# Probability sums added by POOL, keys projected through the score banks, and a reordered top-k stage, in a decoder on one core

### Which function is being tuned?

```python
# third block, 16 heads of 8 channels, per sequence
q, k, v = heads(x @ Wq.T + bq), heads(kv_k), heads(kv_v)     # k and v: projections of y
attn = softmax(q @ k.T * scale, axis=-1)                     # 16 x 56 x 1500
out = merge(attn @ v) @ Wo.T + bo
# first block, 4 heads of 32 channels, per sequence
scores = where(vision_mask, q @ k.T * scale, NEG)            # 4 x 56 x 1500
kth = top_k(scores, 32)[0][..., -1:]
probs = softmax(where(scores >= kth, scores, NEG))           # only the 32 largest remain
context = probs.mean(heads) @ y                              # then projected
```

### Which lines change?

In `cross_attention16`: POOL adds the probabilities of the six units as ScalarE makes them (five additions of 125 x 1792 elements a sequence), and TensorE multiplies the total with ones once (`total`), in the next sequence. The keys are projected into banks 4 to 6, at the end of a sequence and for the one after the next. The waves are spread: one before the first unit, one in each of most units, values in unit 3, two waves at the end. In `top_k_attention`: the product of the averaging matrix with the reciprocal goes from VectorE to ScalarE (two multiplications), the means of heads are split in two around part of the scores, and two more `keep_clock` matmuls are added per sequence.

```diff
 # cross_attention16
+    ADDS = UNITS - 1
+    V_WAVE = 4
-    MAX_BANK, S_BANK, P_BANK = 0, 3, 7
+    MAX_BANK, S_BANK, KEY_BANK, P_BANK = 0, 3, 4, 7
...
 # POOL
+                def add(b, par, u):
+                    pool.wait_ge(exp_done, b * UNITS + (u + 1))
+                    if u == 1 and since(b, 2):
+                        pool.wait_ge(totalled, b - 1)
+                    before = pt[:, 0] if u == 1 else added[:, par]
+                    pool.tensor_tensor(added[:, par], before, pt[:, u % 2], ALU.add).then_inc(units_added, 1)
+                    pool.wait_ge(units_added, b * ADDS + u)
+
+                def body(i, par, b):
+                    if since(b, 1):
+                        add(b - 1, 1 - par, UNITS - 1)
+                    if more(b):
+                        mask_queries(b + 1, 1 - par)
+                    for u in range(1, UNITS - 1):
+                        add(b, par, u)
...
 # TensorE
                     for j in range(2):
                         n = 2 * u + j
                         for g in range(4):
-                            pe.matmul(k.bank(P_BANK, 0, GS, p0=32 * g, p1=32 * g + 32), v[:, par, n, group(g)],
-                                      pt[:, u % 2, g, j, :], start=(n == 0), stop=False)
+                            mm = pe.matmul(k.bank(P_BANK, 0, GS, p0=32 * g, p1=32 * g + 32), v[:, par, n, group(g)],
+                                           pt[:, u % 2, g, j, :], start=(n == 0), stop=(n == KT - 1))
+                    mm.then_inc(summed, 1)
+
+                def total(b, par):
+                    pe.wait_ge(units_added, b * ADDS + ADDS)
+                    for j in range(2):
                         for g in range(4):
                             mm = pe.matmul(k.bank(P_BANK, SUM_AT, SUM_AT + GS, p0=32 * g, p1=32 * g + 32), ones[0:KW, 0:32],
-                                           pt[:, u % 2, g, j, :], start=False, stop=(n == KT - 1))
-                    mm.then_inc(summed, 1)
+                                           added[:, par, g, j, :], start=(j == 0), stop=(j == 1))
+                    mm.then_inc(totalled, 1)

                 def body(i, par, b):
-                    loaded = i * 16 + 16 if par == 0 else i * 16 + 32
-                    if since(b, 1):
-                        sums(b - 1, 1 - par, UNITS - 1)
+                    other = 1 - par
                     rows(b, par)
                     if more(b):
-                        keys(b + 1, 1 - par, loaded)
+                        tops(b + 1, other, 0)
                     scores(b, par, 0)
                     if more(b):
-                        values(b + 1, 1 - par)
+                        tops(b + 1, other, 1)
+                    if since(b, 1):
+                        total(b - 1, 1 - par)
                     scores(b, par, 1)
+                    if more(b):
+                        tops(b + 1, other, 2)
                     sums(b, par, 0)
+                    scores(b, par, 2)
                     if more(b):
-                        tops(b + 1, 1 - par, 0)
-                    for u in range(2, UNITS):
-                        scores(b, par, u)
-                        if more(b):
-                            tops(b + 1, 1 - par, 2 * u - 3)
-                        sums(b, par, u - 1)
-                        if more(b) and u < UNITS - 1:
-                            tops(b + 1, 1 - par, 2 * u - 2)
...
+                        tops(b + 1, other, 3)
+                    sums(b, par, 1)
+                    scores(b, par, 3)
+                    if more(b):
+                        values(b + 1, other)
+                    sums(b, par, 2)
+                    scores(b, par, 4)
+                    if more(b):
+                        tops(b + 1, other, 4)
+                    sums(b, par, 3)
+                    scores(b, par, 5)
+                    if more(b):
+                        tops(b + 1, other, 5)
+                    sums(b, par, 4)
+                    sums(b, par, 5)
+                    if more(b):
+                        tops(b + 1, other, 6)
+                    if before(b, 2):
+                        keys(b + 2, par, i * 16 + 32, range(2))
+                    if more(b):
+                        tops(b + 1, other, 7)
+                    if before(b, 2):
+                        keys(b + 2, par, i * 16 + 32, range(2, 3))
...
 # ScalarE
                     if since(b, 1) or u >= 2:
                         act.wait_ge(summed, b * UNITS + (u - 1))
+                        act.wait_ge(units_added, b * ADDS + (-1, 0, 1, 1, 2, 3)[u])
...
 # VectorE: read_out before wave 2, the rest of finish before wave 4
+                    for w in range(WAVES):
+                        if w == 2 and since(b, 1):
+                            read_out(b - 1)
+                        if w == V_WAVE and since(b, 1):
+                            finish(b - 1)
+                        if more(b):
+                            read_tops(b + 1, 1 - par, w)
...
 # top_k_attention, TensorE
                     if since(b, 2):
-                        means(b - 2, par, (b + 2) if ahead(b, 1) else NB)
+                        means(b - 2, par, made, range(KT // 2))
+                        keep_clock(2)
                     if ahead(b, 1):
-                        scores(b + 1, 1, 1 - par, coming)
+                        scores(b + 1, 1, 1 - par, coming, range(2))
+                    if since(b, 2):
+                        means(b - 2, par, made, range(KT // 2, KT))
+                    if ahead(b, 1):
+                        scores(b + 1, 1, 1 - par, coming, range(2, 3))
...
 # top_k_attention, ScalarE, called before count(b, 1, par)
+                def joins(b, par):
+                    act.wait_ge(rc_ready, b + 1)
+                    if since(b, 2):
+                        act.wait_ge(am_ready, b - 1)
+                    for t in range(2):
+                        act.mul(joinn[:, par, t, :], join[:, :], rc[:, par, t:t + 1]).then_inc(join_ready, 1)
...
 # top_k_attention, VectorE
-                    dve.tensor_tensor(joinn[:, par, :, :], bcast(join[:, :].rearrange("p (a t) -> p a t", a=1), 1, 2),
-                                      bcast(rc[:, par, :].rearrange("p (a t) -> p a t", t=1), 2, S),
-                                      ALU.mult).then_inc(join_ready, 1)
+                    dve.sem_inc(rc_ready, 1)
```

More of the change, by code:

```diff
@@ L989, in cross_attention16 @@
         ones = k.sb(st, "ones", [D, KW])
-        zeros = k.sb(st, "zeros", [KW, SUM_AT + GS])
         parts = k.sb(st, "max_parts", [R, 2, 3 * WAVES])
@@ L994, in cross_attention16 @@
         pt = k.sb(st, "probs_t", [KW, 2, 4, 2, GS])
+        added = k.sb(st, "added_probs", [KW, 2, 4, 2, GS])
         own_out = k.sb(st, "own_out", [D, 4, S])
@@ L1000, in cross_attention16 @@
                  "tops_ready", "tops_read", "neg_ready", "rows_ready", "rows_moved", "scores_ready", "exp_done",
-                 "summed", "out_read", "sp_turns", "own_v")
+                 "summed", "units_added", "totalled", "out_read", "sp_turns", "pool_turns", "own_v")
         with signals(nc, *names) as (filled, wk_turned, wk_kept, ctx_in0, ctx_in1, q_masked, k_ready, k_moved, v_ready, v_moved,
                                      tops_ready, tops_read, neg_ready, rows_ready, rows_moved, scores_ready, exp_done,
-                                     summed, out_read, sp_turns, own_v), nc.Block() as block:
+                                     summed, units_added, totalled, out_read, sp_turns, pool_turns, own_v), nc.Block() as block:
             ctx_in = (ctx_in0, ctx_in1)
@@ L1032, in _, with mask_queries @@
                 pool.wait_ge(filled, 2)
-                pool.memset(zeros[:, :], 0.0).then_inc(filled, 1)
-                pool.wait_ge(filled, 3)
-                def body(i, par, b):
-                    if since(b, 1):
-                        pool.wait_ge(q_masked, b)
+                def mask_queries(b, par):
                     if since(b, 2):
                         pool.wait_ge(k_ready, b + 1)
+                        pool.sem_inc(pool_turns, 1)
                     pool.tensor_tensor(qm[:, par].rearrange("p (h t) -> p h t", h=HEADS),
@@ L1044, in body, with keys @@
                                        ALU.mult).then_inc(q_masked, 1)
+                    pool.wait_ge(q_masked, b + 1)
+                def add(b, par, u):
[12 more added lines that the diff above has]
+                        add(b, par, u)
+                mask_queries(0, 0)
                 over_pairs(pool, body)
+                add(NB - 1, 1, UNITS - 1)
             @block.tensor
             def _(pe):
[L1049 to L1054, removed]
+                def keys(b, par, loaded, chunks):
+                    if 0 in chunks:
+                        pe.wait_ge(ctx_in[par], loaded)
+                        if since(b, 2):
+                            pe.wait_ge(exp_done, (b - 1) * UNITS)
+                    for c in chunks:
```

(103 more changed lines are left out.)

### What does the profiler show before the change?

One profiled execution on the slowest core, in us unless ns is written; L12 is line 12 of the kernel. 1 busy time (PEld: TensorE's weight loads), 2 busy tenths in 40 slices (PEclk: granted clock), 3 DMA queues, 4 the chain that ended last, 5 costly groups with the idle time before them and its releaser, 6 DMA issues. The chain is left out here.

```text
span 4739.0 us, 84131 instructions
## 1 busy us (share of the span) xinstructions
PE 3967.9 (84%) x31843; PEld 2529.2 (53%) x31843; DVE 2442.8 (52%) x5102; ACT 1845.9 (39%) x2784; POOL 719.1 (15%) x669
## 2 busy tenths in 40 slices
PE   6998983279889997978988999999999677876898
PEld 2776762135457775535544555556555444543565
DVE  4778886722455553239953444444444444554443
ACT  4554651134434433452212333333333345554433
POOL 0444440000110000006630000000000111220100
PEclk7887876689989998989988999999999889888899
DMA  1221210001013331100000000000000000000254
GB/s 54 59 60 55 63 50 0 0 30 61 15 47 89 87 84 47 55 20 1 1 17 16 17 17 17 17 17 21 18 16 7 8 7 7 0 7 4 62 151 112
DMA packets 51709, 167.20 MB, mean 35 GB/s; under 512 B 18842, under 2 KB 20701, under 8 KB 51341
## 3 DMA queue, kind: packets, MB, share of 16 engines
q1 hardware_dynamic: 51469, 163.69, 12.1%
HBM read 162.41 MB, written 1.22 MB: 35 GB/s over the span
## 5 line engine op out<-in xcount | busy, mean ns | idle before, releaser
L1192 DVE TENSOR_REDUCE max_parts<-ps 112x3 f32<-112x1500 f32 x256 | 440.6, 1721 | 591.7 <-PE ps L1074 591.7
L1169 ACT ACTIVATE probs_t<-ps 125x1792 f32<-125x1792 f32 x192 | 319.5, 1664 | 507.7 <-PE ps L1098 507.7
L1074 PE MATMUL ps<-keys_t,q_masked 32*112 32x500 f32 x1536 | 289.0, 638 | 70.3 <-DVE max_parts L1192 68.8
L1095 PE MATMUL ps<-q_masked,keys_t 32*125 32x224 f32 x3072 | 325.2, 361 | 2.7 <-ACT probs_t L1169 1.8
L1098 PE MATMUL ps<-neg_max_rows,ones 1*125 1x224 f32 x3072 | 284.2, 353 | 0.0
L806 PE MATMUL ps<-ctx_t,q_ctx 97*112 97x500 f32 (+1 forms) x576 | 266.5, 600 | 4.7 <-ACT q_ctx L889 2.8
L1435 ACT ACTIVATE hidden<-ps,expert_w 128x448 f32<-128x448 f32 x272 | 172.5, 634 | 240.6 <-PE ps L1406 217.6
L959 DVE TENSOR_REDUCE max_parts<-ps 112x1 f32<-112x500 f32 (+1 forms) x288 | 194.4, 675 | 118.6 <-PE ps L806 112.4
L1109 PE MATMUL ps<-probs_t,values 125*32 125x224 f32 x3072 | 226.0, 367 | 32.5 <-issue 32.3
L1095 PEld LDWEIGHTS ps<-q_masked,keys_t 32*125 32x125 f32 x3072 | 202.1, 182 | 71.3 <-issue 53.6
L2137 PEld LDWEIGHTS ps<-join_norm,exps 112*125 112x125 f32 x1536 | 215.3, 229 | 41.8 <-issue 41.8
(11 more groups left out here) (419 smaller groups left out, 7563.1 us busy)
## 6 DMA issues: line engine op xcount, KB each, us to landing
ctx_t<-in_ctx_t SPq DMA_DIRECT2D x96, 562.5 KB, 5.0
ctx_r<-in_ctx_r SPq DMA_DIRECT2D x96, 509.2 KB
ctx_cols<-in_ctx_t SPq DMA_DIRECT2D x32, 562.5 KB, 4.2
gate_rows<-gates_l SPq DMA_DIRECT2D x16, 896.0 KB, 5.4
ctx_r<-in_ctx_r SPq DMA_DIRECT2D x96, 59.1 KB
expert_w<-in_L0f_e SPq DMA_DIRECT2D x9, 514.5 KB, 3.7
expert_w<-in_L1f_e SPq DMA_DIRECT2D x8, 514.5 KB, 3.6
enc_ff<-in_L2f_ff SPq DMA_DIRECT2D x4, 514.5 KB, 3.4
```

The costliest lines, as they stand in the source:

```text
L1074: mm = pe.matmul(k.bank(MAX_BANK + i % 3, 0, K3, p1=R), qm[group(g), par, at:at + R], kt[group(g), par, c * K3:(c + 1) * K3], start=True, ...
L1095: pe.matmul(k.bank(S_BANK + g, 256 * j, 256 * j + GS, p1=KW), kt[group(g), par, n * KW:(n + 1) * KW], qm[group(g), par, g * GS:(g + 1) * G ...
L1169: act.activation(pt[:, u % 2], score_banks(), ACT.Exp).then_inc(exp_done, 1)
L1192: dve.tensor_reduce(parts[:, par, 3 * w:3 * w + 3], k.ps[0:R, MAX_BANK:MAX_BANK + 3, 0:K3], AX.X, ALU.max).then_inc(tops_read, 1)
```

### How fast was the old version?

| what | value |
| --- | --- |
| median of 3 runs | 4733.38 us |
| profiled execution: time, span | 4740.81 us, 4739.0 us |
| busy in the span: PE, VectorE, ScalarE, POOL | 84%, 52%, 39%, 15% |
| 16-head stage, 3000 to 3100 us: PE, VectorE, ScalarE, POOL busy; granted clock | 93.14, 43.54, 36.22, 5.07 us of 100; 1.00 |
| top-k stage, 500 to 600 us: the same | 97.01, 81.20, 60.37, 52.10 us of 100; 0.86 |
| top-k stage, 600 to 700 us: the same | 79.84, 83.34, 49.46, 37.89 us of 100; 0.80 |

### What happened to the run time?

The edit cost 1.8% of the run time.

The changed kernel takes 4819.24 us, the median of 4 runs (4818.09 to 4821.9), against 4731.76 us before: ratio 1.0177, 95% interval 1.016 to 1.0194. It is slower by 87 us, or 1.8%.

What follows compares the result with a forecast made beforehand. Score-maxima waves, not TensorE, were taken to set 16-head units 2 to 5, and a busy VectorE the top-k stage. Saving 3.0 us times 31 sequences, about 95, plus 45: 4733 - 95 - 45 = 4593 us, range 4520 to 4665.

Steps and rivals of the forecast that it cites:

- durations at full clock: 16-head stage: walking the new order with the durations read from the kernel before gives 32.1 us a sequence, against 35.75 before.
- its terms, 21, 10 and 1.4: 16-head sequence, in us: six score units with exponentials 21; rows, keys and last waves 10; wait for the maxima 1.4.
- POOL's additions "off the path": 16-head stage: five POOL additions, 3.4 or 4.0 us each, with the mask 19 to 22 us, do not lengthen the sequence.
- The walk itself: 16-head stage: the new order followed step by step gives 32.1 us a sequence, plus 0.6 us for VectorE.
- the 35.75 us read for a sequence before: 16-head stage of the kernel before: one sequence taken as 34.06 + 1.69 us, the start of the subtraction.
- the waves set the pace of the units before: 16-head units 2 to 5: two score-maxima waves of 2.93 us each, 5.9 us, outlast scores and exponential, some 3.6 us.
- VectorE behind POOL: 16-head stage: VectorE's two-input operations can wait behind POOL, so 0.6 us a sequence is added.
- The top-k term: Top-k stage: the 1.87 us product leaves VectorE for ScalarE; of 60 us in 32 sequences, 45 counted, since TensorE work is added.
- The named way to be slower: 16-head stage: additions at POOL's comparison rate, 6.6 us each, cost 38 us a sequence, about 4760 us; slower given 0.03.

### Why was the prediction wrong?

The prediction was 4593 us, 95 us saved in the 16-head stage and 45 us in the top-k stage; 4819.24 us was measured.

**The main cause.** The changed kernel is slower because TensorE now stands idle at two places of a sequence of the 16-head stage, at the head of each (1.0 and 0.6 us, a short set of matmuls apart) and in unit 2 of most (mostly 2.2 us), and behind many of these stretches its granted clock falls from 2.4 to 1.2 GHz and stays there for some 3 to 31 us. Its mean from 2500 to 3500 us is 0.82 where it was 0.97. With a third probability buffer alone, which takes the stretch of unit 2 away, the kernel took 4666.5 us; with three unused matmuls at the head of a sequence alone, which fill the other though they add work, 4703.87 us; with both, 4588.05 us at a clock of 1.00. The same matmuls put where TensorE was not waiting gave 4851.48 us. On clocks of 0.82 and 0.97, about 36% of the changed stage runs at half clock and 6% of the old: of 1300 and 1176 us that is some 470 and 70 us, of which by estimate up to half is lost, some 235 and 35. That difference, up to 200 us, is more than the 124 us that the stage lost; the new order's own gain makes up the rest.

The Trainium skill ("TensorE: Matmul & The Clock Gate", section "A second HAM failure mode: psum-queue depth-cycling") tells of a kernel whose clock swung because TensorE idled briefly between groups of matmuls; the traces here agree, with clocks of 0.82 and 1.00 for the kernel with and without the idle stretches.

**The step that failed: durations at full clock.** The prediction walked the new order with durations from a stretch at a clock of 1.00, and found 32.1 us a sequence, with a wait of 1.4 us for the maxima in it (its terms, 21, 10 and 1.4, add up to 32.4); with 0.6 us more for VectorE it forecast 32.7 us. Measured were 40.7 us, the mean of the 27 sequences between the heads at 2521.5 and 3621.7 us. The prediction took the wait at the head for 1.4 us of time and did not ask what the clock does behind it. The wait was sized well (1.0 us for the maxima and 0.6 us for the mask), its price was not: filled with unused matmuls, it gave back 115 us.

**The second step: POOL's additions "off the path".** The prediction counted POOL's time, 19 to 22 us of a sequence, and found room (4 x 3.98 + 3.98 + 1.69 = 21.6 us were measured). It missed a dependency: the exponential of unit 2 writes the buffer that the first addition reads, so it waits for the whole of that 3.98 us addition. TensorE's waits there, up to 2.4 us and some 43 us in the stage, were not in the sum, nor the clock behind them: the third buffer gave back 153 us. An engine with time to spare still sets when a buffer comes free.

**What held.** The walk itself: once the clock is full and that wait is gone, a sequence takes 33.8 us (with 2.6 us of unused matmuls at its head) where 32.7 was predicted, and the kernel with the third buffer and the unused matmuls, which the prediction did not have, takes 4588 us where 4593 was. That these two lie so close is partly luck: the 35.75 us read for a sequence before belong to one without the long "issue" stretch, and the mean before was 37.6 us (one stretch in 75.1 us, two sequences), so that both ends of the subtraction were too small; the stage got 102.7 us shorter (1073.5 for 1176.2 us) where 95 were predicted.

That the waves set the pace of the units before was right (one wave from 3109.72 to 3112.66 us, 2.94 us, as the 2.93 read), but little hung on it: TensorE waited 61.4 us for them in 1150 us, about 2 us a sequence, and 2.2 us in all after they were spread. But the kernel with the new order alone, and no addition on POOL, took 4749.02 us, at a clock of 0.91, and the idle head stayed; so the order that was to bring the gain made one of the two idle stretches.

**VectorE behind POOL.** 0.6 us a sequence were added for this. The product of sums and reciprocals took 2.75 us where it had taken 0.22, in the shadow of an addition, so 2.5 us more (without POOL's additions it took 0.22 us again), but at a point where VectorE had time (before the reduction behind the values it was idle for 5.7 us); no wait of TensorE is put down to it. The Trainium skill ("SBUF — State Buffer", section "Who interferes with whom") says that a VectorE operation with two SBUF inputs contends with a GpSimd operation that reads SBUF; the 2.75 us agree, as this product reads both inputs from SBUF. The two products with one input in PSUM took 0.39 us each, as before.

**The top-k term.** 45 us were predicted and 45.5 measured, but not for the reason given. Without the two added filling matmuls the stage ended 23 us later, at a clock of 0.86 in place of 0.95 (0.82 before): half the gain came with them and the clock, in a stage where the prediction counted these matmuls as a cost.

**The named way to be slower**, additions at 6.6 us each and about 4760 us, did not occur: they took 3.98 us. The time came out above it all the same, through the clock.

### What carries over to other kernels?

A new order is judged by the long idle stretches that it leaves on TensorE, and by how often, not by the sum of its waits: 214 waits of some 0.3 us with one long one in two sequences left the clock at 0.97, 1.6 us at every head and 2.2 us in the unit 2 of most sequences brought it to 0.82, and filling one of them with useless matmuls paid 115 us. Read the granted clock beside the busy share, since the busy share was nearly the same (91 and 92%) at 0.97 and 0.82. When an engine off the path becomes a reader of a shared buffer, count from which point the writer must wait for it: one more buffer was worth 153 us here.

### What did the runs show of the hardware?

An idle stretch does not cost its own length: some 43 us of waits, all but 4 of them taken away with the third buffer, gave back 153 us. The fall is not certain: in the changed kernel the clock stayed at 1.00 behind 1.6 us of idling at 2847 us, and fell for some 30 us behind 1.6 us at 2885 us. Nor do the two stretches act alone: with the head filled by unused matmuls, 26 waits of 2.2 to 2.4 us were left in unit 2 from 2500 to 3500 us, each with 3 to 3.5 us at half clock behind it, and the clock was still 0.96; with the third buffer, so only the head idle, 15 falls in 27 sequences lasted 6.5 to 31 us each, and it was 0.89. So the shorter stretch, at the head, cost the clock more than the longer one. The kernel before had stretches of 2.3 to 2.9 us too, one in two sequences; behind 7 of the 13 its clock fell, each time for 3.5 us, as behind this one:

```profile
3117.98 0.98 PE L1109 MATMUL ps<-probs_t,values 125*32 125x224 f32 x8 [2.57 <-issue]
```

Why half clock lasts 3 us in one place and 30 in another is not settled by these runs.

Those stretches of the kernel before, 32.3 us in 13, have no counterpart after the change (0.4 us, once). Nothing in the prediction spoke of them, and what made them was not tried. They stand where the loop over two sequences starts again, and from 2500 to 3500 us the DMA queue for instructions moved 116 packets before and 11 after the change; that fetching instructions made them is a guess, and the new order without POOL's additions moved 124 and had only two such waits, of up to 0.9 us.

An addition of two fp32 operands of 1792 elements in POOL took 3.98 us, 2.22 ns an element, as the top-k product (3.36 us for 1500, 2.24 ns), and not at the mask's rate (1.69 us for 896, 1.89 ns).
